# A graph network's second node stage gathers by sender, stores the rows in order and loads them as windows; attention splits a sum and normalises on ScalarE

## The edit

In the convolution GpSimd gathers eight tiles a group by the senders of the edges in order; the sync queue stores them to a table in device memory and loads each group's window of nine tiles from it, once the stores of the group and of the next one have landed. The sender list stays in on-chip memory (beside the edge weights) from the message stage on. In attention the sum of gathered rows and edge features is made in two halves, the second one after the scores, and the normalised rows are made by ScalarE, eight instructions of 64 columns with a scale per partition, instead of one VectorE product.

```diff
+        senders = ew_all[:].bitcast(i32)
...
         def convolution():
...
+                    def put_rows(b):
+                        sp.wait_ge(gathered[b.h], (b.round + 1) * 16 * WIDE)
+                        sp.sem_inc(s["sp_passed"], 1)
+                        sp.dma_start(rows_of(gathered_t, b.g), sent[b.h][:]).then_inc(put[b.h], 16)
+
+                    def load_rows(b):
+                        if b.at(-2).exists:
+
+                            sp.wait_ge(s["weighed"], b.g - 1)
+                            sp.sem_inc(s["sp_passed"], 1)
+                        sp.wait_ge(put[b.h], (b.round + 1) * 16)
+                        sp.sem_inc(s["sp_passed"], 1)
+                        if b.at(1).exists:
+
+                            sp.wait_ge(put[1 - b.h], (b.at(1).round + 1) * 16)
+                        sp.sem_inc(s["sp_passed"], 1)
+                        start = sp.value_load(starts[0:1, bass.ds(b.g * WIDE, 1)], min_val=0, max_val=ROWS)
+                        sp.dma_start(in_rows[b.h][:], gathered_t[bass.ds(start, WINDOW), :].rearrange("(k p) d -> p k d", p=P)).then_inc(rows_loaded[b.h], 16)
+
                     def step(b):
                         if b.k == 0 and b.fixed:
                             load(b)
+                            put_rows(b)
+                            put_rows(b.at(1))
+                            load_rows(b)
+                        if b.at(2).exists:
+                            put_rows(b.at(2))
                         if b.at(1).exists:
+                            load_rows(b.at(1))
                             load(b.at(1))
...
-                        for k in range(K):
-                            pool.indirect_dma_start(in_rows[b.h][:, k, :], None, y1_t,
-                                                    bass.IndirectOffsetOnAxis(ap=sums.index[b.h][:, k:k + 1], axis=0)
-                                                    ).then_inc(rows_loaded[b.h], 16)
+                        for t in range(WIDE):
+                            pool.indirect_dma_start(sent[b.h][:, t, :], None, y1_t,
+                                                    bass.IndirectOffsetOnAxis(ap=index[b.h][:, t:t + 1], axis=0)
+                                                    ).then_inc(gathered[b.h], 16)
...
+                    def take_index(b):
+                        if b.at(-2).exists:
+
+                            dve.wait_ge(gathered[b.h], b.round * 16 * WIDE)
+                        nc.vector.tensor_copy(index[b.h][:], senders[:, b.tiles]).then_inc(s["index"], 1)
...
                             weigh(b)
-                            if b.at(2).exists:
-                                sums.take_index(b.at(2), 0)
+                            if b.at(3).exists:
+                                take_index(b.at(3))
...
         def attention():
...
+                    def scaled(b):
+                        act.wait_ge(s["rstd"], b.g + 1)
+                        if b.at(-1).exists:
+
+                            act.wait_ge(s["kept"], b.g)
+                            act.wait_ge(s["x3_psum"], b.g)
+                        for t in range(WIDE):
+                            ins = nc.scalar.activation(x3[:, t, :], centred[:, t, :], ACT.Copy, scale=rstd[:, t:t + 1])
+                        ins.then_inc(s["x3"], 1)
...
                             root(l)
+                            scaled(l)
...
-                        nc.vector.tensor_tensor(h24[:], h24[:], w_rows[b.h][:], ALU.add).then_inc(s["hw"], 1)
+                        nc.vector.tensor_tensor(h24[:, :, D:2 * D], h24[:, :, D:2 * D], w_rows[b.h][:, :, D:2 * D], ALU.add).then_inc(s["h4_sum"], 1)
...
                         nc.vector.tensor_tensor(below[:], score[:], top[:], ALU.subtract).then_inc(s["score"], 1)
+                        nc.vector.tensor_tensor(h24[:, :, 0:D], h24[:, :, 0:D], w_rows[b.h][:, :, 0:D], ALU.add).then_inc(s["h2_sum"], 1)
...
-                        if l.exists:
-                            dve.wait_ge(s["rstd"], l.g + 1)
-                            if l.at(-1).exists:
-
-                                dve.wait_ge(s["kept"], l.g)
-                                dve.wait_ge(s["x3_psum"], l.g)
-                            nc.vector.tensor_tensor(x3, centred[:], per_group(rstd[:]), ALU.mult).then_inc(s["x3"], 1)
```

More of the change, by code:

```diff
@@ L219, in build @@
         dump_row_i, dump_row = sb("dump_row_i", [P, 1], i32), sb("dump_row", [P, 1])
-        ew_all = sb("ew_all", [P, GROUPS * TILES])
+        ew_all = sb("ew_all", [P, GROUPS * TILES + WIDE])
+        senders = ew_all[:].bitcast(i32)
         dis_all = sb("dis_all", [P, GROUPS * TILES])
@@ L365, in build @@
             loads = [
-                (ew_all, io["ew_cols"]),
+                (ew_all[:, 0:GROUPS * TILES], io["ew_cols"]),
                 (We1x[0:D, :], io["We1"][D:P]), (We1x[D:P, :], io["We1"][0:D]),
@@ L2296, in message_stage @@
                 b1234, b_rest = in_x_all(PART_ROWS, WIDE, 4 * D), in_x_all(PART_ROWS, WIDE, 4 * D)
-                src_cols = buf("src_cols", [P, EDGE_TILES], i32)
                 ew_cols, negative_cols = [buf(n, [P, EDGE_TILES]) for n in ("ew_cols", "negative_cols")]
@@ L2435, in step @@
                             sp.dma_start(own_rows(received_t, g.g), recv_out).then_inc(s["recv_stored"], 16)
-                    sp.dma_start(src_cols[:], io["src_tp"]).then_inc(s["cols_loaded"], 16)
+                    sp.dma_start(senders[:, 0:EDGE_TILES], io["src_tp"]).then_inc(s["cols_loaded"], 16)
                     turns(sp, step, drain=3)
@@ L2749, in biases @@
                         link(dve.memset(signed_senders[:, EDGE_TILES:], 0))
-                        link(dve.scalar_tensor_tensor(signed_senders[:, 0:EDGE_TILES], src_cols[:], 2.0, negative_cols[:], ALU.mult, ALU.add))
+                        link(dve.memset(senders[:, EDGE_TILES:], 0))
+                        link(dve.scalar_tensor_tensor(signed_senders[:, 0:EDGE_TILES], senders[:, 0:EDGE_TILES], 2.0, negative_cols[:], ALU.mult, ALU.add))
                         link(dve.tensor_copy(ntype_all_f[:], ntype_i[:]))
@@ L2767, in take_index @@
                             dve.wait_ge(s["scat_idx"], b.g - 1)
-                        nc.vector.tensor_copy(idx[b.h][:], src_cols[:, b.tiles]).then_inc(s["idx"], 1)
+                        nc.vector.tensor_copy(idx[b.h][:], senders[:, b.tiles]).then_inc(s["idx"], 1)
                     def r_remainder(b, i):
@@ L2918, in convolution @@
                 s = c.enter_context(phase_semaphores(nc, "f1_", SUM_NAMES + (
+                    "gathered0", "gathered1", "put0", "put1",
                     "weighed", "o", "neg", "exp", "centred", "square", "sum_sq", "log", "rstd", "typed", "typed_psum", "typed_T", "proj", "h",
@@ L2925, in convolution @@
                 sums = Sums(c, "f1_", s)
+                gathered, put = [[s[f"{n}{h}"] for h in range(2)] for n in ("gathered", "put")]
+                index = [c.enter_context(nc.sbuf_tensor(f"f1_senders{h}", [P, WIDE], i32)) for h in range(2)]
+                sent = [c.enter_context(nc.sbuf_tensor(f"f1_sent{h}", [P, WIDE, D], f32)) for h in range(2)]
                 in_rows = [c.enter_context(nc.sbuf_tensor(f"f1_rows{h}", [P, K, D], f32)) for h in range(2)]
@@ L2979, in step @@
                             return
+                        if b.at(-2).exists:
+                            pool.wait_ge(put[b.h], b.round * 16)
+                            pool.sem_inc(passed, 1)
                         pool.wait_ge(s["index"], b.g + 1)
-                        if b.at(-2).exists:
-                            pool.wait_ge(s["weighed"], b.g - 1)
                         pool.sem_inc(passed, 1)
-                        for k in range(K):
-                            pool.indirect_dma_start(in_rows[b.h][:, k, :], None, y1_t,
-                                                    bass.IndirectOffsetOnAxis(ap=sums.index[b.h][:, k:k + 1], axis=0)
-                                                    ).then_inc(rows_loaded[b.h], 16)
+                        for t in range(WIDE):
+                            pool.indirect_dma_start(sent[b.h][:, t, :], None, y1_t,
+                                                    bass.IndirectOffsetOnAxis(ap=index[b.h][:, t:t + 1], axis=0)
+                                                    ).then_inc(gathered[b.h], 16)
                     turns(pool, step)
@@ L3099, in weigh @@
                             dve.wait_ge(s["agg"], b.g - 1)
-                        dve.wait_ge(rows_loaded[b.h], (b.round + 1) * 16 * K)
+                        dve.wait_ge(rows_loaded[b.h], (b.round + 1) * 16)
                         weights = numbers_all[:, bass.ds(b.g, 1), 1, :].rearrange("p g k -> p (g k)")
@@ L3138, in step @@
                         if b.k == 0 and b.fixed:
-                            sums.take_index(b, 0)
-                            sums.take_index(b.at(1), 0)
+                            take_index(b)
+                            take_index(b.at(1))
```

(10 more changed lines are left out.)

## The computation

```python
# layer 2: convolution with normalised edge weights
deg  = segment_sum(ew_f, dst_f)                  # self loops included
norm = dis[src_f] * ew_f * dis[dst_f]            # dis = rsqrt(deg)
out  = segment_sum(norm[:, None] * (x @ W)[src_f], dst_f) + b
x = layernorm(x + elu(0.9 * out + 0.1 * x))

# layer 3: typed projections and attention over one score per edge
h1, h2, h3, h4 = [project(x, W_k, b_k, node_type) for k in 1..4]
w5e = einsum('mf,mfh->mh', edge_attr_16, W5[edge_type]) + b5[edge_type]
num = sum(h3[dst] * (h4[src] + w5e), axis=-1)
score = softmax((num / sqrt(16))[:, None], axis=-1)[:, 0]
out = h1 + segment_sum(score[:, None] * (h2[src] + w5e), dst)
x = layernorm(x + out)
```

## Baseline

| What | us |
|---|---|
| Time, median of 3 runs (lowest, highest) | 3977.98 (3967.22, 3980.01) |
| Profiled execution: its own time, its span | 3967.88, 3966.0 |
| Convolution, 2100 to 2650: VectorE, GpSimd, TensorE, ScalarE busy | 479.78, 428.16, 408.37, 253.68 of 550 |
| Attention, 2740 to 3340: the same | 579.35, 459.46, 426.78, 202.69 of 600 |
| Signed means, 3420 to 3900: the same | 425.25, 363.85, 162.58, 94.25 of 480 |
| Granted TensorE clock in these three stretches (share of full speed) | 0.85, 0.89, 0.60 |
| GpSimd's issue time between gathers, convolution and attention stretch | 115.5, 114.8 |

### Its profile

How to read it: one execution, slowest core, us unless ns; L and a number is a source line. 1 busy time by engine, 2 the same in 40 slices (tenths; PEclk the granted TensorE clock), 3 DMA queues, 4 the chain that set the end, 5 groups by cost and what they waited for, 6 DMA issues and landing times. The chain is left out here.

```text
span 3966.0 us, 87871 instructions
## 1 busy us (share of the span) xinstructions
PE 2555.5 (64%) x27690; PEld 2023.1 (51%) x27690; DVE 2833.5 (71%) x6644; ACT 1254.0 (32%) x2848; POOL 2815.7 (71%) x2374
## 2 busy tenths in 40 slices
PE   0767767767677674998967777775776777233332
PEld 0555555555555553666645555554555555233332
DVE  3565665565656655656658888886999998588887
ACT  0222222222222221555534444442333333111111
POOL 2577777777777774777767777765777775677774
PEclk9777777777777776999987888887888888565655
DMA  8465555555655554666644444445676775355554
GB/s 332 115 133 123 124 124 121 126 122 122 133 122 123 124 119 82 154 162 166 164 109 101 114 115 110 115 104 143 188 192 189 195 192 162 91 121 122 122 122 96
DMA packets 1038855, 544.86 MB, mean 137 GB/s; under 512 B 727890, under 2 KB 954781, under 8 KB 1037158
## 3 DMA queue, kind: packets, MB, share of 16 engines
q1 hardware_dynamic: 924264, 435.15, 41.1%
q0 software_dynamic: 109888, 82.28, 14.1%
q10 hardware_dynamic: 4638, 26.62, 1.6%
HBM read 323.99 MB, written 219.83 MB: 137 GB/s over the span
## 5 line engine op out<-in xcount | busy, mean ns | idle before, releaser
L2475 POOL DMA_INDIRECT sent_sum<-x_all,m_scat_idx x392 | 667.0, 1701 | 241.6 <-issue 133.3
L3248 POOL DMA_INDIRECT f_h_rows<-h_t,f_index x441 | 490.8, 1113 | 188.4 <-issue 123.0
L2986 POOL DMA_INDIRECT f_rows<-y_t,f_index x441 | 470.0, 1066 | 138.6 <-issue 126.8
L2463 POOL DMA_INDIRECT x_all<-in_x,m_idx x392 | 419.2, 1069 | 156.5 <-issue 111.0
L3540 POOL DMA_INDIRECT f_sent<-z_t,f_senders x392 | 410.4, 1047 | 167.2 <-issue 111.2
L538 PE MATMUL bank<-f_third,f_S 128*128 128x64 bf16 x3381 | 438.6, 217 | 0.0
L538 PE MATMUL bank<-f_rest,f_S 128*128 128x64 bf16 x3381 | 438.4, 218 | 0.0
L538 PE MATMUL bank<-f_rows,f_S 128*128 128x64 bf16 x1127 | 179.6, 238 | 386.6 <-DVE f_third L2231 386.6
L2776 DVE TENSOR_TENSOR x_all<-bank,m_r_parts 128x512 f32<-128x512 f32 x147 | 82.1, 558 | 436.1 <-ACT m_r_parts L2637 436.1
L538 PEld LDWEIGHTS bank<-f_third,f_S 128*128 128x128 bf16 x3381 | 374.4, 114 | 0.0
L538 PEld LDWEIGHTS bank<-f_rest,f_S 128*128 128x128 bf16 x3381 | 373.1, 114 | 0.6
(11 more groups left out here) (300 smaller groups left out, 8161.3 us busy)
## 6 DMA issues: line engine op xcount, KB each, us to landing
f_w_rows<-w_t SPq DMA_DIRECT2D x49, 576.0 KB
sent_sum<-x_all ACTq DMA_DIRECT2D x12, 2096.0 KB, 29.7
m_src_row<-in_src_lin SPq DMA_DIRECT2D x49, 512.0 KB
w_t<-x_all SPq DMA_DIRECT2D x49, 512.0 KB
f_own<-own_t SPq DMA_DIRECT2D x98, 256.0 KB
h_t<-f_h_out SPq DMA_DIRECT2D x98, 256.0 KB
z_t<-f_z_out SPq DMA_DIRECT2D x98, 256.0 KB
x_all<-in_x_T SPq DMA_DIRECT2D x49, 288.0 KB
```

The source lines that it names most:

```text
L2463: pool.indirect_dma_start(sent_x[b.h][:, t, :], None, io["x"], bass.IndirectOffsetOnAxis(ap=idx[b.h][:, t:t + 1], axis=0)).then_inc(gather ...
L2475: pool.indirect_dma_start(sent_sum[k], bass.IndirectOffsetOnAxis(ap=scat_idx[e.h][:, t:t + 1], axis=0), rows_b[e.h][:, t, :], None, comput ...
L2986: pool.indirect_dma_start(in_rows[b.h][:, k, :], None, y1_t, bass.IndirectOffsetOnAxis(ap=sums.index[b.h][:, k:k + 1], axis=0)).then_inc(r ...
L3248: pool.indirect_dma_start(h24_rows[b.h][:, k, :], None, h24_t, bass.IndirectOffsetOnAxis(ap=sums.index[b.h][:, k:k + 1], axis=0)).then_inc ...
```

## A guess before measuring

The prediction took VectorE to bound both stages, the convolution (instead of GpSimd) and attention; 35 us from the convolution plus 22 us from attention, 57 us off 3978 us, gave 3921 us, range 3890 to 3952.

## Measured

Run time went down by 0.56%.

The changed kernel takes 3953.01 us (median of 5 runs, 3950.45 to 3956.75) against 3974.83 us before (5 runs): a ratio of 0.9944, interval 0.9926 to 0.9963. It is faster, by 22 us, where 57 us were forecast and 3890 to 3952 us was the range.

What follows compares the result with a forecast made beforehand.

Steps and rivals of the forecast that it cites:

- 35 us for the convolution: Convolution: eight gathers instead of nine save 1.05 us a group, 52 us over 49 groups; 17 us of fill stand against it.
- 22 for attention: Attention, bound by VectorE at 13.0 us a group: net 0.5 us less, counted as 0.45, over 49 groups 22 us.
- the sum is 35 + 22: Whole kernel: convolution 35 us plus attention 22 us, 57 us off 3978 us, with no term for other stages.
- The reason given for keeping only 0.45: Attention: GpSimd, about 12.5 us a group of busy and issue time, then stands beside VectorE, so 0.45 of 0.5 us counts.
- The fill: Convolution start: first weighing needs two groups gathered, stored and loaded back, one group (11 us) and about 6 us transfers more, 17 us.
- the forecast 11.25: Convolution: VectorE, not GpSimd, becomes the limit at about 11.25 us a group, 1.05 less.
- without that wait VectorE needs about 11.2 us: Convolution: of VectorE's 12.3 us a group, 1.13 is waiting for gathered rows; the rest is work and short gaps.
- The other way out: Convolution: TensorE's granted clock falls from 0.85 to 0.60, making the kernel some 4050 us; chance of slower 0.03.
- path to slower: Convolution: at clock 0.60 TensorE's 9.2 us a group become 13, the stage takes 14.3 a group, about 2 more.

## Review

### Why the prediction was wrong: placement took back 23 us in a stage it never looked at

**The main cause.** The prediction summed 35 us for the convolution and 22 for attention and took every other stage as unchanged. The kernel gained 22 us. In the two traces the convolution and attention give 22.7 and 20.9 us, and the first node stage, which the diff does not touch, takes 23.4 us more. The reason is the sender list: it took over the edge weights' buffer, and that buffer was widened by 32 bytes per partition for it, which moved the stage's transferred buffers by 32 bytes. The first node stage runs four loads a group into buffers that had begun at a multiple of 256 bytes; now they began 32 bytes behind one. Its DMA time per packet rose from 19.5 to 22.5 ns, TensorE's wait for the last load from 20.3 to 35.3 us in a stretch of 380 us, and the stage's bias products ran over 478.5 instead of 455.7 us. Shown both ways: the changed kernel with a gap that makes the shift 256 bytes takes 3924.96 us instead of 3953.01, with that stage back at 454.6 us; the kernel before with 32 unused bytes in that place takes 3992.95 us against 3974.95 (ratio 1.0044, 1.0027 to 1.0062).

**The step that failed** is the sum's silent term "the sum is 35 + 22": zero for all that lies outside the two stages. The full diff has a line that reaches outside them, the wider buffer (the excerpt printed ahead does not show it), and the prediction gives it no price. By the traces the kernel gained 17.8 us, 39 less than forecast: the first node stage accounts for 23.4 of them, the convolution, 22.7 instead of 35, for 12.3, and the rest is within 4 us. The time lies 1 us outside the range; either of the two misses alone would have left it inside.

**Loads, not stores.** With only the load targets of that stage 32 bytes off, the kernel before takes 3991.08 us (ratio 1.0046, 1.0024 to 1.0068) and the bias products 475.3 us; with only the store sources off it is 3969.02 us (1.0006, 0.9989 to 1.0022) and 450.4 us. A shift of 64 bytes is no cure: in the changed kernel it left 471.7 us and 22.4 ns a packet. The Trainium skill, in "DMA: Bandwidth & Descriptors", section "How a descriptor splits into AXI transactions", says that a transaction has to begin on a multiple of 256 bytes and that a descriptor (one piece of a transfer) which does not begin on one costs extra beats. The traces fit the 256 (64 bytes off still costs 22.4 ns, 256 bytes off 19.5), but no run here parts it from 128. They differ on the direction: the page words the rule for reads, and here the stores, which read on-chip memory, cost nothing at 32 bytes off (19.2 ns a packet over the whole queue), while the loads, which write into it, do (22.9 ns).

**Attention came out as forecast.** The prediction had VectorE as the bound and counted 0.5 us a group less work, 0.45 us of it kept, 22 us in all. The messages come every 12.74 us instead of 13.19, and the stage is 20.9 us shorter. The two half sums measure 0.742 and 0.752 us against 1.342 for the whole, 0.15 more; the normalising product of 0.678 us is gone from VectorE. The reason given for keeping only 0.45, that GpSimd would then stand beside VectorE, did not hold: GpSimd's waits for the messages grew from 26.1 us in 600 to 47.5 in 580. VectorE's busy time fell by 0.61 us a group (579.35 of 600 us before, 551.90 of 580 after) and its idle time grew by 0.16: before its product of gathered and receivers' rows it now stands idle 12.2 us in all instead of 1.2, and the profile names no cause for it. That the two come to 0.45 is partly luck.

**The convolution: mechanism right, one term too small.** VectorE did become the limit. The fill (the longer start until the first group can be weighed) was forecast at 17 us and measured 15.4: the first weighing comes 28.2 us after the first gather, not 12.8. The period fell from 12.39 us to 11.58, not to the forecast 11.25. The step was "without that wait VectorE needs about 11.2 us": the wait for gathered rows fell from 50.2 us in 550 to 1.5 in 510, but it seems to have given ScalarE and TensorE time to deliver. VectorE's waits for anything but the rows rose from 3.3 us to 16.0 us (5.9 for the squares, 4.6 for the exponentials, 3.6 for the sums, and smaller ones), which is 0.07 and 0.36 us a group. That, 0.29 us, is most of the missing 0.33. This is read from the traces and not shown by a run: none took those waits away.

**The other way out did not happen.** The prediction's path to slower was a fall of TensorE's granted clock in the convolution from 0.85 to 0.60; it was 0.86 from 2130 to 2640 us.

With the shift made 256 bytes the changed kernel takes 0.9882 of the time before (0.9861 to 0.9902), 50 us less by the medians, 3924.96 us where 3921 were forecast. So the sum came near once the untouched stage was back; by the traces its convolution term still stays some 11 us short (643.1 to 618.9 us).

### What to carry to other kernels

A diff that resizes a long-lived buffer moves all that is placed behind it: compare the stages that it does not touch too, by their first and last instruction, before the touched ones are explained. If an untouched stage moved, look at the time per packet of its transfers and at where its load targets begin. Pad a resized buffer so that load targets keep their start's remainder by 256 bytes. What this is worth depends on the stage. The signed means' windows began 192 bytes behind a multiple of 256 in the kernel before, 224 in the changed kernel and on a multiple in the changed kernel with a shift of 64; there the packets of 256 bytes took 18.5, 18.7 and 17.9 ns, and the stage 584.4, 584.2 and 580.9 us. With the shift of 256, again at 192, it took 581.5 us, so no gain of that stage can be put down to placement. And when a wait is taken away, what it hid comes out: other engines' results that had been in time while the engine waited, here 0.29 us a group, belong in the sum (read from the traces, as said above).

### What the runs showed of the hardware that was not expected

- With the first node stage's load targets 32 or 64 bytes behind a multiple of 256, the queue's packets, loads and stores together, took 22.4 to 22.9 ns instead of 19.5 (15 to 18% more engine time, with 98% of the packets at 256 bytes or less); with only its store sources 32 bytes off, 19.2 ns. A remainder of 128 was not tried on this stage.
- At 64 bytes off the packets cost the same as at 32 (22.4 and 22.5 ns), yet the stage took 471.7 and not 478.5 us. Why is open.
- The convolution as it was before, with its nine gathers a group, differs from one profiled run to another with the same buffers in that stage: 643.1, 643.3, 653.2 and 655.6 us in the kernel before and in three with gaps elsewhere that left its buffers in place (the last two of them on one chip, the second on another), with median gathers of 997, 1016, 1045 and 1046 ns. With its buffers moved by 32 bytes it was 652.3 us, within the same spread. With the change it was 620.4, 618.0 and 618.9 us in three kernels with three placements. So the 22.7 us of the two traces may understate what the convolution gained by some 10 us, and much of its shortfall against 35 us may lie within this spread.
